# A fused attention and expert kernel: whole tiles consumed in one step, one PSUM bank per head, and the last sums on TensorE

### What is the reference?

```python
x = hidden                                           # (4, 2048, 256)
x = x + layernorm(attn(layernorm(x)))
x = x + layernorm(ffn(layernorm(x)))

# attn: q, k, v from three 256x256 products; one number per head and token: zk = k @ Wproj.T, zq = q @ Wproj.T
# bw = softplus(log_bandwidth) + 1e-4
# out_i = sum_j max(0, 1 - |zq_i - zk_j| / bw_h) * v_j / 2048      (by sorting and prefix sums in the reference)

# ffn: shared = (silu(x @ Wg) * (x @ Wu)) @ Wd * sigmoid(x @ w_s)
# weights of 8 of 64 experts by softmax and top 8; each expert takes its first 128 tokens, in order;
# y = sum over the 8 of w * (silu(x @ Eg) * (x @ Eu)) @ Ed;  return y + shared
```

### What was edited?

TensorE's step n takes all four quarters of tile n. The bank belongs to the head, and the four quarters lie in its four groups of 32 partitions. A bank is thus full at the steps 60 to 63 of a quad, and its copy, transposes and second copy are spread over slots 63 to 8 of the next quad; each transposed bank is now one head's 16 channels for all 16 blocks of tokens. The timetable is shifted by a few slots, and the budget that picks `own` tiles counts this output with less. The attention norm is no longer written back: VectorE computes x - rstd * ctx in one instruction, for the first three batches the row's mean * rstd is kept and added in the bias of the last norm, and GpSimd's 128x1024 subtraction goes. In the expert loop the slots come by four experts, and shared work, hits and slots are placed behind the expert's own instructions. All of x1 is loaded during the experts; the two arrays are added by identity matmuls into PSUM, from which the statistics and the norm read. The buffers of the last stage go from 14 to 10.

```diff
-            ahead += 7 - beside[n] - (11 if q and 1 <= i < 7 else 0)
+            ahead += 7 - beside[n] - (7 if i in (63, 0, 1, 3) else 4 if i in (2, 4, 6, 8) else 0)
...
+    for n in range(NTILE // 4):
+        for h in range(2):
+            take(("ys", n, h), 2 * (n % 4) + h)
...
 def slots_in_step(n):
 
-    if n == 0:
-        return 1
-    if n % 8 == 3 and n // 8 + 2 < 8:
-        return n // 8 + 2
-    return None
+    return [(g, i) for g in range(1, 8) for i in range(2) if n == (3 * i if g == 1 else 8 * g - 10 + 4 * i)]
+
+
+def hits_in_step(n):
+
+    return [(c, i) for c in range(1, 4) for i in range(2) if n == 16 * c - 14 + 4 * i]
...
         def tile_used(n):
 
-            if n % 64 == 63:
-                k, m = use["q", n // 64, 3]
+            if n % 64 >= 60:
+                k, m = use["q", n // 64, n % 4]
                 return full[k], m + 1
-            return s_used, n + 1 - n // 64
+            return s_used, n + 1 - 4 * (n // 64)
...
-        NY = 14
-        AHEAD_Y = 9
-        q_f = [sem(f"q_f{i}") for i in range(NG)]
-        q_o, q_o2 = sem("q_o"), sem("q_o2")
-        s_fs, s_nm, s_fa, s_fo = sem("s_fs"), sem("s_nm"), sem("s_fa"), sem("s_fo")
+        NY = 10
+        AHEAD_Y = 8
...
+            sp.wait_ge(s_idx, 16)
+            for n in range(NX1, NG):
+                k, m = use["ed", 48 + 2 * (n - NX1)]
+                sp.wait_ge(full[k], m + 1)
+                sync_x1(n, q_px)
+            k, m = use["dn", b, 3, 3]
+            sp.wait_ge(full[k], m + 1)
             for c in range(2):
                 sp.wait_ge(q_sc[c], 16 * sum(chain_of(i) == c for i in range(NE)))
-            k, m = use["dn", b, 3, 3]
-            sp.wait_ge(full[k], m + 1)
-            for n in range(AHEAD_Y):
-                sync_load(n)
+                for n in range(3):
+                    sync_load(n, c)
+            for n in range(3, AHEAD_Y):
+                for c in range(2):
+                    sync_load(n, c)
             for n in range(NG):
                 sp.wait_ge(s_fo, n + 1)
-                sp.dma_start(outv[n], yt[n % NY][0]).then_inc(q_o2 if n < NG - NY else q_o, 16)
+                sp.dma_start(outv[n], yt[n % NY][0]).then_inc(q_o[min(n, NG - NY)], 16)
                 if n + AHEAD_Y < NG:
-                    sync_load(n + AHEAD_Y)
-            sp.wait_ge(q_o2, 16 * (NG - NY))
-            sp.wait_ge(q_o, 16 * NY)
+                    for c in range(2):
+                        sync_load(n + AHEAD_Y, c)
+            for n in range(NG - NY):
+                sp.wait_ge(q_o[n], 16)
+            sp.wait_ge(q_o[NG - NY], 16 * NY)
             sp.wait_ge(q_zero, 48)
 
-        def sync_load(n):
-            if n == NY:
-                sp.wait_ge(q_o2, 16 * (NG - NY))
-            for c in range(2):
-                sp.dma_start(yt[n % NY][c], Yv[c][n]).then_inc(q_f[n], 16)
-            if n >= NX1:
-                sync_x1(n, q_f[n])
+        def sync_load(n, c):
+            if n >= NY and c == 0:
+                sp.wait_ge(q_o[n - NY], 16)
+            sp.dma_start(yt[n % NY][c], Yv[c][n]).then_inc(q_f[n % NY], 16)
...
         def tensor_step(n):
 
-            if n < 1024:
-                pe.wait_ge(s_bump, n + 1)
-            first = n % 64 if n % 64 < 4 else None
-            for c in [c for c in (3, 2, 1, 0) if c != first] + [c for c in (first,) if c is not None]:
-                t = n - c
-                if not 0 <= t < 1024:
-                    continue
-                q, kb, j = t // 64, t // 4 % 16, t % 4
-                if t % 64 == 0:
-                    k, m = use["q", q, c]
-                    if m:
-                        pe.wait_ge(empty[k], m)
-                o = kb * C + (4 * (q % 4) + j) * D
-                ins = pe.matmul(ps[c][32 * j:32 * j + 32, :], V[:, o:o + 32], tile(t)[:, 512 * c:512 * c + 512],
+            q, kb, j = n // 64, n // 4 % 16, n % 4
+            k, m = use["q", q, j]
+            pe.wait_ge(s_bump, n + 1)
+            if kb == 0 and m:
+                pe.wait_ge(empty[k], m)
+            o = kb * C + (4 * (q % 4) + j) * D
+            for c in range(4):
+                ins = pe.matmul(ps[k][32 * c:32 * c + 32, :], V[:, o:o + 32], tile(n)[:, 512 * c:512 * c + 512],
                                 start=(kb == 0), stop=(kb == KB - 1))
-                if t % 64 == 63:
-                    ins.then_inc(full[c], 1)
-                elif c == 3:
-                    ins.then_inc(s_used, 1)
+            ins.then_inc(full[k] if kb == KB - 1 else s_used, 1)
...
-                    if q and 1 <= i < 5:
-                        tensor_quad_out(q - 1, i - 1)
+                    if q and i in (0, 2, 4, 6):
+                        tensor_quad_out(q - 1, i // 2)
...
+                for unit in shared_in_step(n):
+                    tensor_stage(unit)
+                for g, i in slots_in_step(n):
+                    tensor_slots(g, i)
+            for n in range(NG):
+                if n < 12:
+                    pe.wait_ge(q_f[n % NY], 32 * (n // NY + 1))
+                else:
+                    pe.wait_ge(s_fs, n - 11)
+                for h in range(2):
+                    k, m = use["ys", n, h]
+                    pe.wait_ge(empty[k], m)
+                    for c in range(2):
+                        ins = pe.matmul(ps[k][:, :], ident[:, :], view(yt[n % NY][c], 512 * h, [[1, 512]]), start=(c == 0),
+                                        stop=(c == 1))
+                    ins.then_inc(full[k], 1)
...
                 for i in range(4):
-                    ins = act.activation(yt[n % NY][0][:, i, :], yt[n % NY][0][:, i, :], ACT.Identity,
-                                         bias=nm[n][:, i:i + 1], scale=1.0)
-                ins.then_inc(s_fa, 1)
+                    k, m = use["ys", n, i // 2]
+                    ins = act.activation(yt[n % NY][0][:, i, :], ps[k][:, 256 * (i % 2):256 * (i % 2) + 256], ACT.Identity,
+                                         bias=nm[n][:, i:i + 1], scale=rs[n % NF][:, i:i + 1])
+                    if i % 2:
+                        ins.then_inc(empty[k], 1)
...
             elif what == "cn":
                 dve.wait_ge(s_crs, 4 * b + k + 1)
-                c4 = ctxn[:, 4 * k:4 * k + 4, :]
-                vector_norm(k, rows4(c4), rows4(c4), s_cn, i)
+                dve.wait_ge(q_a[k], 16 * (b + 1))
+                for t in (2 * i, 2 * i + 1):
+                    x_t = x_of(b, k)[:, t, :]
+                    ins = dve.scalar_tensor_tensor(x_t, ctxn[:, 4 * k + t, :], nrs[k][:, t:t + 1], x_t, ALU.mult, ALU.add)
+                if i:
+                    ins.then_inc(s_xs, 1)
             elif what == "xs":
...
-            dve.tensor_copy(view(ctxn[:, 0, 0:1], 4 * t * C + 64 * (q % 4), [[C, 4], [16, 4], [1, 16]]),
+            dve.tensor_copy(view(ctxn[:, 0, 0:1], 64 * (q % 4) + 16 * t, [[C, 4], [4 * C, 4], [1, 16]]),
...
-                    if q and 1 <= n % 64 < 7:
-                        vector_quad_out(q - 1, n % 64 - 1)
+                    if q and n % 64 in (2, 4, 6, 8):
+                        vector_quad_scale(q - 1, n % 64 // 2 - 1)
+                    if q < 15 and n % 64 == 63:
+                        vector_quad_copy(q, 0)
+                    elif q and n % 64 in (0, 1, 3):
+                        vector_quad_copy(q - 1, (n % 64 + 3) // 2)
...
         def vector_tail(v):
             b = last
+            for t in range(4):
+                vector_quad_scale(15, t)
             for k in range(3):
-                vector_quad_scale(15, k)
                 vector_both(v, "cst", b, k)
             vector_stage(v, "xs", b, 0)
             vector_both(v, "xst", b, 0)
...
+                for c, i in hits_in_step(n):
+                    vector_hits(c, i, v)
+                for unit in shared_in_step(n - 1):
+                    if unit[0] == "dn":
+                        vector_stage(v, "dn", b, unit[2], unit[3])
+                    elif unit[4]:
+                        vector_stage(v, "gu", b, unit[2], unit[3])
+                for g, i in slots_in_step(n - 1):
+                    vector_slots(g, i, v)
+            vector_sums(0, v)
...
+                if 12 <= n + 3 < NG:
+                    dve.wait_ge(q_f[(n + 3) % NY], 32 * ((n + 3) // NY + 1))
+                    t = yt[(n + 3) % NY][0]
+                    dve.tensor_tensor(t, t, y_of(last, n - 9), ALU.add).then_inc(s_fs, 1)
                 if n + 1 < NG:
-                    vector_sum(n + 1, v)
-                s = n % NF
-                dve.wait_ge(s_fa, n + 1)
+                    vector_sums(n + 1, v)
+                k, m = use["ys", n, 1]
+                dve.wait_ge(empty[k], m + 1)
                 if n == 0:
-                    dve.wait_ge(q_px, 16 * (NX1 + 3))
-                for i in range(4):
-                    ins = dve.scalar_tensor_tensor(yt[n % NY][0][:, i, :], yt[n % NY][0][:, i, :], rs[s][:, i:i + 1], x1s[n][i],
```

(95 more changed lines are left out.)

### Where does the old version spend its time?

The page is one execution under the profiler, slowest core; times in us unless marked ns, Lnnn a source line. Parts: engine busy times, 40 slices in busy tenths (PEclk is TensorE's granted clock), DMA queues, the critical chain, the costliest instruction groups (busy, mean ns, idle before and its releaser), DMA issues.

```text
span 2403.4 us, 30276 instructions
## 1 busy us (share of the span) xinstructions
PE 1969.0 (82%) x11666; PEld 716.3 (30%) x11666; DVE 1993.8 (83%) x2847; ACT 1951.5 (81%) x1290; POOL 992.5 (41%) x372
## 2 busy tenths in 40 slices
PE   7689889799679899986798999768999896899920
PEld 4333233222112222221222222212222223577710
DVE  4597898887998898989998989999989997544348
ACT  3597998998999999999998999999999995122223
POOL 1100100100427457444185285442773573376754
PEclk9899999999889999998898999989999998898965
DMA  6325243435130202131202021312120206588889
GB/s 225 142 96 185 68 171 123 143 129 178 56 105 11 98 24 81 43 115 53 88 21 92 21 92 34 112 62 79 32 82 23 99 3 153 132 223 217 190 210 306
DMA packets 182231, 259.26 MB, mean 108 GB/s; under 512 B 22472, under 2 KB 162376, under 8 KB 173896
## 3 DMA queue, kind: packets, MB, share of 16 engines
q1 hardware_dynamic: 167600, 237.83, 29.9%
q0 software_dynamic: 12288, 18.88, 4.3%
q10 hardware_dynamic: 2200, 0.60, 0.1%
HBM read 187.25 MB, written 70.03 MB: 107 GB/s over the span
## 4 chain that ended last, share of the span: by engine, by line
PE 36%; ACT 29%; DVE 22%; POOL 5%; issue 5%; DMA 3%; SPq 0%; DVEq 0%; POOLq 0%; ACTq 0%
ACT TB L1100 28%; PE ps L902 14%; DVE TB L1420 8%; PE ps L806 6%; PE ps L843 4%; DVE TB L1442 4%; PE ps L851 3%; DVE st L1154 2%; PE ps L994 2%; POOL scr L1593 2%; PE ps L790 1%; POOL rs L1575 1%; POOL ve L1573 1%; DVE TB L1418 1%; PE ps L952 1%
## 5 line engine op out<-in xcount | busy, mean ns | idle before, releaser
L1100 ACT ACTIVATE TB<-ZB,nzk 128x2048 f32<-128x2048 f32 x938 | 1798.5, 1994 | 129.7 <-PE ps L902 80.3
L902 PE MATMUL ps<-TB,V 128*32 128x512 f32 x8192 | 1114.1, 631 | 229.4 <-DVE TB L1420 218.8
L1420 DVE TENSOR_SCALAR TB<-TB 128x2048 f32<-128x2048 f32 x938 | 1132.4, 1230 | 80.9 <-ACT TB L1100 78.3
L1593 POOL TENSOR_TENSOR scr<-ebase,scr 128x256 f32<-128x256 f32 x12 | 506.3, 42190 | 0.0
L902 PEld LDWEIGHTS ps<-TB,V 128*32 128x32 f32 x8192 | 189.8, 111 | 899.0 <-DVE TB L1420 540.4
L1573 POOL TENSOR_SCALAR ve<-mv 128x4 f32<-128x4 f32 x56 | 68.5, 1223 | 779.4 <-DVE mv L1158 779.4
L843 PE MATMUL ps<-XF,wsgu 128*128 128x512 f32 x512 | 282.7, 646 | 3.4 <-DVE TB L1318 3.4
L1442 DVE SCALAR_TENSOR_TENSOR TB<-ZB,kz 128x2048 f32<-128x2048 f32 x86 | 216.6, 2518 | 6.3 <-PE ps L902 6.2
L1591 POOL TENSOR_TENSOR scr<-ebase,scr 128x4 f32<-128x4 f32 x12 | 35.1, 2921 | 348.7 <-DVE scr L1284 348.7
L1133 ACT ACTIVATE ZB<-ps 128x128 f32<-128x128 f32 x64 | 17.7, 277 | 186.5 <-PE ps L994 186.5
L843 PEld LDWEIGHTS ps<-XF,wsgu 128*128 128x128 f32 x512 | 83.0, 194 | 179.1 <-issue 171.7
(11 more groups left out here) (191 smaller groups left out, 1618.3 us busy)
## 6 DMA issues: line engine op xcount, KB each, us to landing
ZB<-zq_rows SPq DMA_DIRECT2D x64, 1024.0 KB, 7.1
scr<-fused_w SPq DMA_DIRECT2D x48, 512.0 KB, 3.4
TB<-in_egu_w SPq DMA_DIRECT2D x44, 256.0 KB, 3.7
y_rows<-zero SPq DMA_DIRECT2D x20, 512.0 KB, 4.7
fused_w<-TB SPq DMA_DIRECT2D x4, 2048.0 KB, 14.7
TB<-y_rows SPq DMA_DIRECT2D x16, 512.0 KB, 8.4
XF<-in_x SPq DMA_DIRECT2D x24, 256.0 KB, 4.4
v_rows<-scr SPq DMA_DIRECT2D x24, 256.0 KB, 2.2
```

Of the source, the lines that this page charges most:

```text
L902: ins = pe.matmul(ps[c][32 * j:32 * j + 32, :], V[:, o:o + 32], tile(t)[:, 512 * c:512 * c + 512], start=(kb == 0), stop=(kb == KB - 1))
L1100: act.activation(tile(e), zrow(head), ACT.Abs, bias=nzk[b][:, kb * H + g:kb * H + g + 1], scale=1.0).then_inc(s_abs, 1)
L1420: dve.tensor_scalar(T, T, 1.0, 1.0, ALU.min, ALU.subtract).then_inc(s_bump, 1)
L1593: pool.tensor_tensor(E4[:, :, 0:64], view(ebase[:, 0:1], 0, [[0, 4], [0, 64]]), E4[:, :, 0:64], ALU.pow).then_inc(s_ex, 1)
```

### How long did it take before?

| what | before |
| --- | --- |
| median of 3 runs | 2398.84 us |
| profiled execution, its own time | 2404.75 us |
| span in the trace | 2403.4 us |
| TensorE matmuls busy | 1969.0 us (82%) |
| VectorE busy | 1993.8 us (83%) |
| ScalarE busy | 1951.5 us (81%) |
| GpSimd busy | 992.5 us (41%) |
| 800 to 2000 us: ScalarE / VectorE / TensorE busy | 1167.4 / 1111.9 / 1039.3 us |
| 2100 to 2300 us (experts): the same | 49.8 / 79.7 / 184.9 us |
| 2300 to 2404 us (last sums): the same | 27.7 / 77.9 / 0.7 us |

### What did the forecast say?

The prediction took ScalarE to set the pace of the long distance stage, with VectorE close to its limit. Main stage -26, experts -4 and last stage -7 us took 2398.8 to 2362 us, between 2328 and 2390 us 8 times in 10.

### What happened to the run time?

New time over old: 0.961, so faster.

The changed kernel took 2308.44 us (median of 4 runs, 2301.63 to 2311.22), the kernel before 2400.82 us beside it (median of 4, 2394.26 to 2408.76): a ratio of 0.961, 95% interval 0.9573 to 0.9647. That is 92 us less, where 37 us were forecast.

The account below looks back on a forecast made before the run.

Parts of the forecast that it names:

- What ScalarE regains from the early release: Distance stage: tiles freed in their own step let ScalarE run further ahead; 15 us back of 80 us idle.
- not more, since VectorE is over 90% busy too: Distance stage: the reason given for expecting only 15 us of ScalarE's 80 us of waits on TensorE back.
- in gaps of one to three microseconds around the ends of quads: Distance stage: where the prediction placed ScalarE's 80 us of idle time that ended on TensorE.
- The budget: Distance stage: about 8 more tiles wholly on VectorE, 15 us less for ScalarE, about 21 us more for VectorE; counted 11 us.
- The experts: Expert stage: TensorE busy 47.1 of 50 us, so the new order was to gain 4 us.
- the new order removes bubbles, not work: Expert stage: with TensorE busy 47.1 of 50 us, only idle gaps would go; -4 us.
- The last sums: Last stage: seven late x1 loads leave it, about 10 us of traffic; TensorE's sums eat part, leaving -7 us.
- The part feared: Last stage: half-clock TensorE needs 140 us, not 78; with VectorE limiting the main stage, about 2430 us; slower by over 0.3%: 0.09.
- Waiting for all four heads ahead of the first norm: Last stage: the first norm waits for all four heads, at a cost of about a microsecond.

### Why was the prediction wrong?

The kernel got 92 us faster, 2400.8 to 2308.4 us, ratio 0.961 (0.9573 to 0.9647); the forecast was 37 us, 2362 us, with 2328 us as the lowest. The direction held, the size did not.

**The main cause is the early release of the tiles.** With all of the change kept, and ScalarE and VectorE, which make the tiles, made to wait before tile e until TensorE has used tile e-5 instead of e-8, as the three steps of delay before had it, the kernel took 2356.6 us: 48 of the 92 us are back, and the distance stage is 50.0 us longer with the same instructions.

**What ScalarE regains from the early release: forecast 15 us, measured about 50.** The prediction named the mechanism, that a tile is freed in its own step so that ScalarE can run further ahead, and cut it down, "not more, since VectorE is over 90% busy too". That step failed. VectorE's idle time was not a reserve that ran out. It was the other face of the same loss: before, ScalarE waited 80 us for TensorE and VectorE 78 us for ScalarE. With all eight buffers the two waits fell to 22 and 25 us together; with three held back again they were 70 and 86 us. That they came in turns, as extra work beside the tiles fell now on one engine and now on the other and five buffers couldn't carry either over it, is my reading; no run varied that work alone. The nearest bound is ScalarE's own time, 1,799 us of a stage of 1,838 us, and not a mean of two busy shares.

The prediction also put these waits in the wrong place, "in gaps of one to three microseconds around the ends of quads". In the trace of the kernel before they are 102 waits, 72 of them under 1 us, and 61 of the 80 us lie in the slots 8 to 55 of a quad, away from its ends. And it took the stage for about 1,960 us, of which ScalarE's 938 tiles fill 1,798; the stage was 1911.6 us, with ScalarE busy for 1820.7 of it.

**The budget: forecast 8 tiles and 11 us, measured 6 tiles and little.** The budget picks the tiles that VectorE makes wholly, 92 in the changed kernel. With the old formula and its 86 tiles the kernel took 2311.6 us, with the ratio to the kernel before that the changed kernel has (0.9611 and 0.961); its distance stage was 6.4 us longer in one trace. Here the caution about VectorE pointed the right way, and even the 11 us that it left were too many.

**The experts: forecast 4 us, measured 18.** The step that failed was "the new order removes bubbles, not work", which took TensorE's busy 47.1 of 50 us for work. Part of it was a slow clock. In that stage TensorE was busy for 211.5 us at a granted clock of 0.92 before, and for 195.3 us at 1.00 after, with the same matmuls. With the expert loop's old order put back alone the kernel took 2325.8 us, 17 us more, with the stage at 230.6 us and a clock of 0.91. In that trace TensorE ran at half clock, 1.2 GHz, for 41.0 us of the stage, in eight stretches. Seven of them began while it ran a block of slots (32 short matmul records that find which token fills each slot of eight experts) or within a microsecond of its end. The new order splits each block in two, and the clock stayed at 1.00 throughout the stage. In one of the seven TensorE was busy for only 3.51 of 5 us, with a wait of 1.49 us for VectorE's part of the slots, and then at half clock though busy throughout; in another it was busy for 4.23 of the 5 us in which the clock fell. The old order also had VectorE's preparation for the slots in one piece, but only right ahead of three of the seven; whether the split of the slots alone would do, no run shows.

The Trainium skill, in "TensorE: Matmul & The Clock Gate", section "What's actually happening", says that the throttled state is the default and that activity releases it. The trace agrees in that the clock came back each of the seven times while TensorE was at work, as at 2081.3 us, behind 5 us busy throughout at 0.50. The windows of the experts before had shown the low clock. The prediction quoted the stretch at 0.95; the two behind it had 0.88 and 0.90, and the sum took no price from any of them:

```profile
2150.00:2200.00 50.00, 45.48 (x236) 33.14 (x235) 16.96 (x47) 11.70 (x30) 31.53 (x25) 0.88 0.79 199
2200.00:2250.00 50.00, 48.34 (x273) 39.54 (x273) 23.84 (x63) 11.48 (x30) 37.34 (x29) 0.90 0.85 214
```

**The last sums: forecast 7 us, measured 5.1.** The stage went from 103.0 to 97.9 us. The part feared, TensorE at half its clock during the sums, was there for the first 6 us (clock 0.53) and for 3.4 us later on; between, the clock was 1.00.

**Left out of the sum:** GpSimd's 12 subtractions held VectorE up; a distance instruction of 2.35 us took 4.46 us beside one. With them and the old norm put back alone the kernel took 2315.5 us, 7 us more, within what the intervals leave open. Waiting for all four heads ahead of the first norm was put at about 1 us and not added; the stage of norms and routing grew by 3.1 us, and no run took that apart.

**At the ends of quads,** where the prediction looked for its gain, the spreading of a quad's output over more slots did nothing that shows: in six slots again, the kernel took 2308.7 us.

With the early release, the subtraction, the burst of a quad's output and the budget all put back as before, the kernel took 2365.5 us, with a distance stage of 1901.1 us. The last 10.5 us of the stage's 74 us belong to TensorE's order over the quarters, to the shifted timetable, or to the spread between executions; which, stays open.

### What carries over to other kernels?

When two engines pass tiles through a ring and each now and then waits for the other, look at both waits together: they can be one loss. Here both fell when buffers came free, until the busier engine was busy for 98% of the stage. Count the buffers that a consumer holds back by working on several tiles at once; here three of eight cost 48 us of 2,308. Where a stage shows TensorE over 90% busy, look at its granted clock in short windows before calling that time work: here the low clock was worth 16 us of 211, and seven of its eight falls in the old order went with blocks of short matmuls.

### What did the runs show of the hardware?

- Four 32-column matmuls at once ran as fast into the four partition groups of one PSUM bank as into four banks: a median of 593 ns a record after and 592 ns before, 1.07 and 1.09 us of busy time a tile.
- TensorE's clock in the expert stage follows the order of the instructions from run to run: 0.98 to 1.00 in six traces with the new order, 0.91 and 0.92 in the two with the old. With the old order put back it fell at each of the stage's seven undivided blocks of slots.
- A 128x1024 subtraction on GpSimd stretches VectorE's distance instruction from 2.35 to 4.46 us when that starts beside it; twelve subtractions raised the mean of the 92 from 2,361 to 2,470 ns.
- The statistics took 418 ns for 256 elements out of PSUM, against 414 ns in SBUF before; ScalarE's last norm took 563 ns out of PSUM with a scale of its own per row, against 496 ns in SBUF with a scale of 1.
